# Attention scores from 32 float32r rows in two row groups, with rotating PSUM pairs

## The edit

q and k are now each split into two float32r parts (high and low), giving four products and 32 rows: q as high, low, high, low and k as high, high, low, low. Heads of odd number lie on partitions 64 and up, the even ones on partitions 0 and up, so that two heads of a pair use two row groups of TensorE. Banks 0 to 5 form three slots of two banks each; scores and exponent products of a pair of heads take the slots in turn, in an order that `score_plan` fixes. One VectorE instruction reduces both banks. The four diagonal blocks of a causal score piece are masked by one 512-column product that starts the bank. The transposed scores' diagonals are masked by a product as before. The loops are written out instead of being repeated over sequences, the scores run one unit and 8 (ring: 12) pieces ahead, v is read in place instead of being copied, and the maxima are transposed as float32 (in the ring in two parts instead of three).

```diff
+def score_pieces(causal):
+    out = []
+    for pair in range(HPG // 2):
+        if causal:
+            out += [(pair, [(qt, qt * P, P, True) for qt in range(4 * i, 4 * i + 4)]) for i in range(2)]
+            out += [(pair, [(qt, 0, CH, False)]) for qt in range(4, TPB)]
+            out += [(pair, [(3, 0, 3 * P, False)]), (pair, [(7, CH, 3 * P, False)])]
+            out += [(pair, [(2, 0, 2 * P, False), (6, CH, 2 * P, False)]),
+                    (pair, [(1, 0, P, False), (5, CH, P, False)])]
+        else:
+            out += [(pair, [(qt, c * CH, CH, False)]) for qt in range(TPB) for c in range(CPB)]
+    return out
+
+def score_plan(causal, pieces, ksteps, early, units):
+    n_s, n_k = len(pieces), len(ksteps)
+    cost_s = [2 * sum(x[2] for x in blocks) * 1.05 + 130 for _, blocks in pieces]
+    cost_e = [2 * (CH - (max(0, kt * P - h * CH) if causal else 0)) * 0.84 + 100 for h, kt in ksteps for _ in range(2)]
+    done_by, slots, last, n_slot = {}, {}, {}, 0
+
+    def place(kind, n):
+        nonlocal n_slot
+        slot = n_slot % 3
+        n_slot += 1
+        before = last.get(slot)
+        slots[kind, n] = (slot, before[1] + 1 if before and before[0] == "score" else 0,
+                          before[1] + 1 if before and before[0] == "exp" else 0)
+        last[slot] = (kind, n)
...
-                    dve.wait_ge(q_out[c], 5 * 16 * b)
+                    dve.wait_ge(q_out[c], 2 * 16 * b)
-                    hi, mid, lo = (q_parts[:, c, i, :] for i in range(3))
-                    link(dve.tensor_copy(hi, work[:, 0, :]))
-                    link(dve.tensor_tensor(work[:, 1, :], work[:, 0, :], hi, ALU.subtract))
-                    link(dve.tensor_copy(mid, work[:, 1, :]))
-                    dve.tensor_tensor(lo, work[:, 1, :], mid, ALU.subtract).then_inc(q_ready, 1)
+                    high, low = (q_parts[:, c, i, :] for i in range(2))
+                    link(dve.tensor_copy(high, work[:, 0, :]))
+                    dve.tensor_tensor(low, work[:, 0, :], high.bitcast(F32), ALU.subtract).then_inc(q_ready, 1)
...
-                if not (first and n < 2):
-                    pe.wait_ge(score_free, v * NC + n - 1)
-                head = HPG * g + s
-                w = min(CH, (qt + 1) * P - c * CH) if causal else CH
-                diag = causal and qt // 4 == c
-                ins = pe.matmul(psum[:, n % 2, 0:w], q_stack[0:SROWS, head, qt * P:(qt + 1) * P],
-                                k_stack[0:SROWS, g if causal else head, c * CH:c * CH + w], start=True, stop=not diag)
-                if diag:
-                    ins = pe.matmul(psum[:, n % 2, w - P:w], ident_b[:, :], mask_s[:, :], start=False, stop=True)
+                slot, reduced, taken = slots["score", n]
+                if reduced:
+                    pe.wait_ge(score_free, reduced)
+                if taken:
+                    pe.wait_ge(e_ready, taken)
+                diagonal = blocks[0][3]
+                if diagonal:
+                    for j in range(2):
+                        pe.matmul(psum[:, 2 * slot + j, :], ident_b[:, :], mask_s[:, :], start=True, stop=False)
+                for i, (qt, k0, w, _) in enumerate(blocks):
+                    o0 = sum(x[2] for x in blocks[:i])
+                    for j in range(2):
+                        lanes = slice(HALF * j, HALF * j + ROWS)
+                        ins = pe.matmul(psum[:, 2 * slot + j, o0:o0 + w],
+                                        q_rep[lanes, 2 * g + pair, qt * P:(qt + 1) * P],
+                                        k_rep[lanes, k_tile(g, pair), k0:k0 + w], start=not diagonal,
+                                        stop=not diagonal or i == len(blocks) - 1)
                 ins.then_inc(score_full, 1)
...
+                src = psum[:, 2 * slot:2 * slot + 2, 0:m * w].rearrange("p s (m w) -> p s m w", w=w)
+                dve.tensor_reduce(dst, src, AX.X, ALU.max).then_inc(score_free, 1)
...
+            def st_pe(pe, u, k, p):
+                b, g = divmod(u, GROUPS)
+                h, kt, off, diag = span(k)
+                slot, reduced, taken = slots["exp", 2 * (NK * u + k) + p]
+                if k == p == 0:
+                    pe.wait_ge(m_in[g], n_mdma * 16 * (b + 1))
+                pe.wait_ge(score_free, reduced)
+                pe.wait_ge(e_ready, taken)
+                q0 = h * CH + off
+                for j in range(2):
+                    lanes = slice(HALF * j, HALF * j + rows)
+                    ins = pe.matmul(psum[:, 2 * slot + j, off:CH], k_rep[lanes, k_tile(g, p), kt * P:(kt + 1) * P],
+                                    q_rep[lanes, 2 * g + p, q0:(h + 1) * CH], start=True, stop=not diag)
+                if diag:
+                    for j in range(2):
+                        ins = pe.matmul(psum[:, 2 * slot + j, off:off + P], ident_b[:, :], mask_t[:, :], start=False,
+                                        stop=True)
+                ins.then_inc(st_full, 1)
...
+                for n in range(NS):
+                    score_pe(pe, n)
+                for i in range(turns):
+                    maxima_pe(pe, 0, i)
+                for n in range(NS, NS + EARLY):
+                    score_pe(pe, n)
+                for u in range(U):
+                    for k in range(NK):
+                        for p in range(2):
+                            st_pe(pe, u, k, p)
+                            for n in range(*done_by[u, k, p]):
+                                score_pe(pe, n)
+                        if k or u:
+                            weigh(pe, *((u, k - 1) if k else (u - 1, NK - 1)))
+                        if u and k == LATE_O:
+                            turn_o(pe, u - 1, 1)
+                        if k == O_AT:
+                            turn_o(pe, u, 0)
+                        if u < U - 1 and M_AT <= k < M_AT + turns:
+                            maxima_pe(pe, u + 1, k - M_AT)
```

More of the change, by code:

```diff
@@ L11 @@
 F32 = mybir.dt.float32
+F32R = mybir.dt.float32r
 BF16 = mybir.dt.bfloat16
@@ new lines, in max_column @@
+def max_column(blocks):
+    row = [0 if diagonal else (2 if k0 >= CH else 1) for _, k0, _, diagonal in blocks]
+    at = [TPB * r + x[0] for r, x in zip(row, blocks)]
+    return at[0], (at[1] - at[0] if len(at) > 1 else 1)
+def score_plan(causal, pieces, ksteps, early, units):
[11 more added lines that the diff above has]
+        last[slot] = (kind, n)
+    for n in range(n_s + early):
+        place("score", n)
+    for u in range(units):
+        first = (u + 1) * n_s + early
+        spent_s = spent_e = 0.0
+        n = first
+        for k in range(n_k):
+            for p in range(2):
+                place("exp", 2 * (u * n_k + k) + p)
+                spent_e += cost_e[2 * k + p]
+                start = n
+                while n < first + n_s and spent_s + cost_s[n % n_s] / 2 <= spent_e / sum(cost_e) * sum(cost_s):
+                    spent_s += cost_s[n % n_s]
+                    n += 1
+                if (k, p) == (n_k - 1, 1):
+                    n = first + n_s
+                done_by[u, k, p] = (min(start, units * n_s), min(n, units * n_s))
+                for m in range(*done_by[u, k, p]):
+                    place("score", m)
+    return done_by, slots
@@ L214, in attention @@
             krows = kv_heads * HD
-            hpu = 1 if causal else HPG
-            n_m = 1 if causal else 3 * TPB
-            rows = MROW + n_m
+            n_m = 1 if causal else 2 * TPB
+            rows = ROWS + n_m
             v_stride = kv_heads * (HD + 1)
-            chunks = [(qt, s, c) for qt in range(TPB) for s in range(HPG) for c in range(CPB)
-                      if not causal or c * CH < (qt + 1) * P]
             ksteps = [(h, kt) for h in range(CPB) for kt in range(TPB) if not causal or kt < 4 * (h + 1)]
-            NC, NK = len(chunks), len(ksteps)
+            NK = len(ksteps)
             K0 = sum(h == 0 for h, _ in ksteps)
-            PER = NC // NK
             O_AT = K0 + 2
[L226 to L230, removed]
+            LATE_O = 2
+            U = GROUPS * B
+            pieces = score_pieces(causal)
+            NS = len(pieces)
+            EARLY = 8 if causal else 12
+            M_AT = 8 if causal else 12
+            turns = 1 if causal else 2
+            done_by, slots = score_plan(causal, pieces, ksteps, EARLY, U)
+            n_mdma = 2 if causal else HPG
+            n_set = 3 if causal else 1
+            n_rows = 0 if causal else 2
             (var_ready, stats_ready, h_ready, ht_full, ht_ready, qkv_full, qk_read, v_read, q_ready, kp_ready,
@@ L272, in prep_dve @@
                 link = Chain(dve, d_link)
-                per = 2 + CPB * (5 if causal else 3)
+                per = 2 + CPB * (3 if causal else 1)
                 def parts(b, c):
@@ L327, in prep_pool @@
                 link = Chain(pool, p_link)
-                per = (5 if causal else 0) + CPB * (4 if causal else 3)
```

(175 more changed lines are left out.)

278 lines of the change are left out of this document (69 added, 209 removed).

## The program it belongs to

```python
x = x + 0.5 * ffn_ref(layernorm(x))      # causal attention (16 heads of 8, 4 key/value heads) + experts
x = x + ssm_ref(layernorm(x))
x = x + 0.5 * ffn_ref(layernorm(x))
x = x + 0.5 * spectral(x)
x = x + ring_ref(layernorm(x))           # 16 heads, not causal, softmax over all 1024 keys
x = x + 0.5 * spectral(x)

# in ffn_ref
scores = jnp.einsum('bqhd,bkhd->bhqk', q, k) * scale
scores = jnp.where(causal, scores, finfo.min)
probs = softmax(scores)
attn = jnp.einsum('bhqk,bkhd->bqhd', probs, v)
```

## Baseline

| what | before |
|---|---|
| median of 3 runs (lowest to highest) | 3851.33 us (3848.01 to 3853.37) |
| the profiled execution: its span, the only time it has | 3848.9 us |
| TensorE busy | 3139.2 us (82%) |
| VectorE busy | 2664.3 us (69%) |
| ScalarE busy | 1682.5 us (44%) |
| first causal stage, first score product to last normalisation | 138 to 748 us |
| second causal stage, the same | 1755 to 2363 us |
| ring stage, the same | 2875 to 3777 us |

### One profiled run, no edit

How to read it: one execution, slowest core, us unless ns; L and a number is a source line. 1 busy time by engine, 2 the same in 40 slices (tenths; PEclk the granted TensorE clock), 3 DMA queues, 4 the chain that set the end, 5 groups by cost and what they waited for, 6 DMA issues and landing times.

```text
span 3848.9 us, 54876 instructions
## 1 busy us (share of the span) xinstructions
PE 3139.2 (82%) x17528; PEld 1323.2 (34%) x17528; DVE 2664.3 (69%) x5187; ACT 1682.5 (44%) x2192; POOL 381.5 (10%) x327
## 2 busy tenths in 40 slices
PE   4599999899974444465999998999748999999996
PEld 1133444366641000121444343666521222222224
DVE  7677777255547999886777772555578887878843
ACT  1045555633215555310555555332101666666673
POOL 5100000000001333350000000000040000000001
PEclk8589999999986555575999998999865999999997
DMA  3300110000000000022010000000060011111000
GB/s 86 88 17 17 25 25 17 1 1 0 0 10 0 0 0 0 16 57 78 17 25 25 17 17 1 1 0 1 6 148 19 20 25 30 30 28 30 18 5 26
DMA packets 63563, 89.03 MB, mean 23 GB/s; under 512 B 11240, under 2 KB 38376, under 8 KB 62568
## 3 DMA queue, kind: packets, MB, share of 16 engines
q1 hardware_dynamic: 63320, 85.86, 9.0%
HBM read 59.87 MB, written 22.54 MB: 21 GB/s over the span
## 4 chain that ended last, share of the span: by engine, by line
PE 61%; DVE 22%; issue 9%; POOL 3%; ACT 2%; SPq 1%; DMA 1%; DVEq 0%; POOLq 0%; ACTq 0%
PE psum L394 15%; PE psum L461 13%; PE psum L732 11%; PE psum L488 9%; DVE q_stack L1191 6%; PE psum L721 6%; DVE m_max L526 5%; DVE m_max L528 4%; DVE q_stack L1186 2%; ACT e_t L619 2%; PE psum L397 1%; PE psum L492 1%; PE psum L202 1%; PE psum L427 1%; PE psum L903 1%
## 5 line engine op out<-in xcount | busy, mean ns | idle before, releaser
L619 ACT ACTIVATE e_t<-psum 128x1024 f32<-128x1024 f32 (+3 forms) x1280 | 1105.0, 897 | 711.6 <-PE psum L488 383.2
L394 PE MATMUL psum<-k_stack,q_stack 96*128 96x512 bf16 (+3 forms) x2560 | 883.3, 379 | 181.5 <-DMA k_stack<-k_dram 69.5
L526 DVE TENSOR_REDUCE m_max<-psum 128x1 f32<-128x512 f32 (+3 forms) x1536 | 792.7, 554 | 317.4 <-PE psum L394 173.5
L528 DVE TENSOR_REDUCE m_max<-psum 128x4 f32<-128x512 f32 x1024 | 650.0, 686 | 154.8 <-PE psum L394 147.6
L488 PE MATMUL psum<-q_stack,k_stack 120*128 120x512 bf16 (+4 forms) x2560 | 719.2, 352 | 32.3 <-issue 22.9
L461 PE MATMUL psum<-e_t,v_unit 128*9 128x512 f32 (+3 forms) x5120 | 594.0, 535 | 1.1 <-ACT e_t L619 0.7
L394 PEld LDWEIGHTS psum<-k_stack,q_stack 96*128 96x128 bf16 x2560 | 224.7, 98 | 1019.6 <-DVE m_max L528 450.2
L732 PE MATMUL psum<-h_t,k_stack 128*128 128x512 f32 x1024 | 466.9, 600 | 8.5 <-DVE e_t L820 8.5
L820 DVE TENSOR_TENSOR e_t<-e_t,psum 128x512 f32<-128x512 f32 x256 | 175.4, 688 | 289.6 <-ACT e_t L861 288.1
L861 ACT ACTIVATE e_t<-psum 128x512 f32<-128x512 f32 x256 | 152.0, 597 | 498.5 <-PE psum L732 498.4
L488 PEld LDWEIGHTS psum<-q_stack,k_stack 97*128 97x128 bf16 (+1 forms) x2560 | 242.7, 99 | 235.3 <-ACT e_t L619 72.4
(11 more groups left out here) (164 smaller groups left out, 2497.8 us busy)
## 6 DMA issues: line engine op xcount, KB each, us to landing
q_stack<-q_dram SPq DMA_DIRECT2D x144, 192.0 KB
q_dram<-q_parts SPq DMA_DIRECT2D x120, 128.0 KB, 2.3
k_stack<-k_dram SPq DMA_DIRECT2D x48, 192.0 KB
k_stack<-k_dram SPq DMA_DIRECT2D x96, 48.0 KB
k_stack<-in_w SPq DMA_DIRECT2D x2, 2048.0 KB, 14.5
k_dram<-k_parts SPq DMA_DIRECT2D x24, 128.0 KB
q_stack<-m_t SPq DMA_DIRECT2D x64, 48.0 KB
q_stack<-in_zero_rows SPq DMA_DIRECT2D x3, 768.0 KB
```

The costliest lines, as they stand in the source:

```text
L394: ins = pe.matmul(psum[:, n % 2, 0:w], q_stack[0:SROWS, head, qt * P:(qt + 1) * P], k_stack[0:SROWS, g if causal else head, c * CH:c * CH ...
L526: ins = dve.tensor_reduce(m_max[:, qt, s, c:c + 1], psum[:, n % 2, 0:w], AX.X, ALU.max)
L528: ins = dve.tensor_reduce(m_max[:, qt, s, 4 * c:4 * c + 4], psum[:, n % 2, :].rearrange("p (j k) -> p j k", k=P), AX.X, ALU.max)
L619: act.activation(e_t[:, k % 2, 2 * p:2 * p + 2, off:CH], psum[:, 3 + 2 * p:5 + 2 * p, off:CH], ACT.Exp).then_inc(e_ready, 1)
```

## On the chip

Change in run time: +14.9%.

The changed kernel takes 4424.68 us (median of four runs, 4409.29 to 4434.22) against 3850.12 us before: the ratio is 1.149, 95% interval 1.146 to 1.151. It is slower by 574 us. The prediction of 3450 us, and its range, missed on the wrong side.

A forecast was written before the change was run, and what follows sets the result against it. TensorE was taken to pace causal steps, VectorE close behind in the ring. Two causal stages at 472 for 610 us, the ring 763 for 902, preparation 5 a stage: about 430 saved, shaded to 400, giving 3450 us, range 3320 to 3650.

The forecast's parts named there:

- 138 were forecast: Each causal attention stage: 34 + 409 + 29 = 472 us forecast for 610.
- that rival: Attention loops: float32r two cycles a column without row-group overlap, or 0.50 clock; causal unit 38 us, kernel about 4,000; chance 0.10.
- That row groups halve the pairs: Attention steps on TensorE: product pairs on rows 0 and 64 run at once, 1.75 us to 0.9 per full step.
- fixed part of 0.15 us per reduction: VectorE reductions: two banks each share the fixed cost, 26 to 22 us a causal unit, 41 to 38 in the ring.
- VectorE then paces the loops: Attention loops: VectorE sets the pace after the change, 28 us a causal unit for 35, 45 for 52 in the ring.
- The ring: Ring attention stage: 57 + 657 + 49 = 763 us for 902, with a unit at 45 us for 52.
- The shorter prologue: Start of the attention stages: one unit and a part, instead of two, is scored ahead at clock 0.50.
- The preparation and the rest: Preparation before the attention stages: fewer VectorE copies save 5 us a stage.

## Looking back

### Why the prediction was wrong

**The main cause.** After the change the score and exponent products, which fill 57% of TensorE's time in the causal loop (132 of 232 us), use 32 or 33 of its 128 rows, where they used 96 or 97 before. Under that mixture the chip grants TensorE its lower clock, 0.50 (1.2 GHz), for nearly the whole of both causal stages, although TensorE is busy 99% of the time in the loop. The causal stages went from 610 and 608 us to 906 and 904; that is 592 us, the whole of the loss of 574, as the ring (902 to 901) and the rest (1729 to 1721) did not move. Two runs show it. With products of 128 rows added to the causal loops, nothing else changed, the clock there was 1.00 and the kernel took 4155.2 us instead of 4424.7: more work, less time. With the same float32r products taken over all 128 rows (the rest zero) it was 1.00 too, and the kernel took 4015.0 us. It was not the overlap of the row groups: with both heads of a pair on one row group, so that few-row products filled 67% of TensorE's time, the clock stayed at 0.50 and the kernel took 5711.1 us. The type has a part in it: with bfloat16 products on the same rows in the same row groups the clock was 0.86 in the causal loop and the kernel took 3730.6 us. An estimate from the run with added products, less what they cost (384 pairs a stage at 0.53 us), puts a causal stage at 568 us at the full clock. The low clock then costs 906 - 568 = 338 us a stage, and without it the change would have gained 42 us a stage, where 138 were forecast.

**The clock was considered, for the wrong reason.** The first step that failed. The forecast put the causal loops at the full clock, and saw the half clock there as a way to the slow side only if TensorE became idle more often. It was less idle than before: a 110 us window of the causal loop has 108.9 us of TensorE work at clock 0.50, where the loop before ran at 1.00 nearly throughout. Busy time as the profile counts it did not say which clock is granted. The Trainium skill, in TensorE: Matmul & The Clock Gate, section Part 1: The HAM clock gate, ties the full clock to the engine having been busy; this case's trace does not agree with that for products on few rows (0.50 at 108.9 of 110 us busy), and the measurement decides. The prediction also gave this side of the outcome 4,000 us, with 38 us for a causal unit (four heads of one sequence), and a chance of 0.10. The kernel took 4,425 us and a causal unit 58.0: at half clock every product on TensorE is slower, the value products of a step, too, which went from 1.05 to 1.90 us. The other half of that rival, float32r at two cycles a column and row groups that do not overlap, did not come true: over all 128 rows two float32r products of 512 columns took 0.46 to 0.57 us one behind the other, against 0.43 for two bfloat16 ones before.

**That row groups halve the pairs.** The second step that failed, and it would have sunk the size of the gain without any clock. The prediction took two 512-column products of 0.22 us each down to a pair in 0.22 (1.75 to 0.9 us for the four pairs of a full step), as the column groups of the value products run. The two products do run side by side, but the pair holds TensorE for 0.43 us at the full clock, as long as two bfloat16 products over 96 or 97 rows before, so four pairs take 1.72 us. The overlap itself is real: on one row group the pair took 1.15 us at half clock, in two 0.72. Bfloat16 in the same two groups took 0.33 us, so the type has 0.10 of the 0.43, and even there 0.11 are left over the 0.22 us of a single product before. The weight loads point to where: a float32r load of 32 rows took 181 ns at the full clock, a bfloat16 one of the same rows 91. That these loads are what remains visible is argued from the numbers, not isolated. The Trainium skill, in TensorE: Matmul & The Clock Gate, section Weight-path perf modes — Fast Weight Load (FWL) and DoubleRow, leaves float32 weights out of the fast load; the trace agrees for float32r, by its 181 against 91 ns.

**VectorE.** The prediction's fixed part of 0.15 us per reduction was right: 1024 columns in two banks took 1224 ns against two times 689. VectorE's busy time in a causal stage fell from 414.6 to 375.9 us, or 2.4 us a unit, where 4 were forecast. The forecast that VectorE then paces the loops, at 28 us a causal unit, failed: TensorE paced them at 58.0, with VectorE busy for 44.6 of 110 us, and VectorE waits longer for TensorE than before. The saving bought nothing.

**The ring.** Forecast 763 us, measured 901 (902 before). At the full clock a unit took 51.7 us, as before, where 45 were forecast (from one normalisation to the next but one: 3750.5 to 3802.2 after, 3295.7 to 3347.4 before). A step takes 3.08 us, from 3760.91 to 3763.99, not 2.8: its four pairs take 1.72 us of it, the value products 0.97, and TensorE waits 0.3 us for ScalarE to empty a slot. The shorter prologue came: 52 us from the first score product to the first exponent product instead of 95, 57 forecast (in the causal stage 44 instead of 67, 34 forecast). But the clock then stayed at 0.50 for 132 us of the ring's loop, where before it had risen within 5 us. At 0.50 a step took 4.72 us (3600.22 to 3604.94), so about 28 steps lost 1.64 us each, an estimate of 46 us, which took back what the prologue gave:

```profile
3600.22 0.79 PE L586 MATMUL psum<-q_rep,k_rep 48*128 48x512 f32 x2
...
3603.11 1.90 PE L603 MATMUL psum<-e_t,v_all 128*9 128x512 f32 x8
3604.94 1.11 PE L612 MATMUL psum<-ident,o_t 128*128 128x128 f32 x4
```

**The preparation and the rest** became 8 us shorter together, where 15 were forecast for the preparation; it has no weight in the outcome.

What stays open: the rule by which the clock rises and falls. Neither the rows in use nor the share of few-row work gives it alone. With bfloat16 on equally few rows the causal loops had 0.86. In the ring of the changed kernel the same steps ran at 0.50 up to 3645 us, with TensorE busy all the time, and then at 1.00 to the end of the loop, with TensorE busy 90% of it. There the few-row products filled 62% of the time (400 of 648 us), more than in the causal loop, but half of them used 48 rows instead of 33. Four rises in the changed kernel, at 273, 321, 2126 and 3645 us, came just after four 128-row products that transpose a finished output; one, at 1034 us, did not, and after others of the kind, at 302, 359 and 3605 us, none came.

### What to carry to other kernels

Before packing narrow products into row groups, look at what else TensorE does in that stretch: where more than half of its time went to float32r products on 32 or 33 rows, the granted clock halved under an engine that looks fully busy, and a few full-row products can be worth more than they cost (here adding work gained 270 us on the changed kernel, though not on the one before). Cost a pair in row groups by its start-to-start time and its weight loads, not by its columns: a pair in two row groups took 0.43 us here, twice a single product, and float32r weights loaded at half the pace of bfloat16 ones. After a change, compare the granted clock by stage before any count of instructions, and use an instruction that was not touched, such as the value products here, as the clock's gauge.

### What the runs showed of the hardware

- TensorE busy 99% of a stretch at a granted clock of 0.50, from 360 to 1040 us of the changed kernel (673.4 us busy of 680), when float32r products of 32 and 33 rows filled 57% of its time; 1.00 with 128-row products added or in their place, and 0.86 with bfloat16 on the same rows.
- The same steps of the ring ran at 0.50 from 3513 to 3645 us and at 1.00 from there to the end of the loop; in the causal loop the clock fell at 348 us, right after 23 us with TensorE busy for 22.8.
- Two float32r products of 512 columns in two row groups hold TensorE for 0.43 us at the full clock and 0.72 at half; in one group 1.15 at half; over all 128 rows, one behind the other, 0.46 to 0.57 at full; two bfloat16 ones in two groups 0.33 at full.
- A float32r weight load of 32 rows takes 181 ns at the full clock and 284 at half, a bfloat16 one 91 at full.
